# Expert rows transposed by VectorE as quarter rows, and x^T K summed over all tokens in place of V per token

## The chip, the core and the metric

The kernel is one launch on one core of a Trainium2 chip. The metric is the device time of that launch in microseconds (us). The engines of the core run side by side and meet through semaphores: TensorE (PE, with its weight loads as PEld), VectorE (DVE), ScalarE (ACT), GpSimd (POOL), and SyncE (SP), which issues most of the DMAs.

## The reference

It is a chain of four layers over 2048 tokens of 512 features, all float32. The change touches the second and the third.

```python
# layer 0, feed-forward: 16 experts, two per token, at most 256 rows per expert
buf = jnp.zeros((E, CAP, D), xt.dtype).at[e, posc].add(x_pairs)
g = jnp.einsum('ecd,eid->eci', buf, W1)
u = jnp.einsum('ecd,eid->eci', buf, W3)
h = silu(g) * u
out = jnp.einsum('eci,edi->ecd', h, W2)
y = (out[e, posc] * weight).reshape(T, K, D).sum(axis=1)
y = y + (silu(xt @ Ws1.T) * (xt @ Ws3.T)) @ Ws2.T        # the shared expert
```

with E = 16, CAP = 256, D = 512 and 352 hidden features. The third layer is a linear attention of 16 heads with 32 features each: Q, K and V are projections of the normalised rows x, K goes through a relu and is weighted with a decay per token, and each head needs two sums over all tokens, of K and of V K^T, before any output can be made. The layers around them, a gated linear attention before and a layer on 256 selected tokens after, are not changed.

## The kernel before

Tokens stand in 16 tiles of 128 partitions, in four blocks of four tiles. The phases run one after the other, each a block of engine programs with a barrier at its end: the gated attention, `route_and_shared` (router and the shared expert for blocks 0 to 2), `experts`, `linear_attention_sums`, `linear_attention`, `selected_layer`. There is no scheduler: each engine runs its own list in the order in which it is written, and waits on semaphores.

`route_and_shared` ends with POOL scattering each token's row to a DRAM tensor `expert_in`, expert after expert. When that is done, SP loads the 256 rows of experts 0 and 1 (line 784), each as two tiles of 128 rows by 512 features.

`experts` works through the 16 experts with two sets of buffers for rows and weights. For each, TensorE does gate and up (line 1028: three groups of hidden features, for each 4 + 4 matmuls with 256 columns), then turns the next expert's rows (line 1016: eight transposes of 128x128 into PSUM), then the down projection (line 1041: six matmuls with 512 columns). ScalarE applies the silu (line 1072), copies the turned rows out of PSUM (line 1064), copies the result out (line 1080) and stores it in `expert_out`. VectorE multiplies silu and up (line 1098). SP loads the next rows once they are turned and the next weights, one transfer for all three matrices, once the down projection is done (lines 990 and 993). A loop runs over pairs of experts. After expert 15 comes the shared expert for block 3 (lines 702 and 714), during which POOL gathers the first expert results (`take`, line 1135), VectorE adds them to the rows (`combine`, lines 1154 to 1158, with the statistics of the layer norm), POOL makes the root (`norm_scale`) and VectorE normalises (line 1167), before it adds the shared expert's output (line 746).

`linear_attention_sums` goes over the four blocks. For each, TensorE turns the normalised rows (line 1277), projects Q (line 1287) and, per tile, K and V (line 1294, four matmuls each); one tile later `add_tile` adds V^T K of that tile in PSUM (line 1267, four matmuls of 128x128). VectorE first combines and normalises all four tiles of the next block and then adds the biases of K (line 1325) and V (line 1331) tile by tile; ScalarE makes the relu with the decay (line 1254). POOL gathers the next block's expert results, adds an output bias to the rows (line 1215), multiplies Q with the decay (line 1219) and sums K (line 1230). At the end the K sum goes through four matmuls with ones (line 1302), and VectorE copies the diagonal blocks of both sums out (lines 1342 and 1343).

## Time and profile before

| | us |
|---|---|
| median of three runs (1205.86 to 1209.76) | 1207.91 |
| the profiled execution, own time | 1211.29 |
| its span, first to last instruction | 1209.1 |
| busy in the span: TensorE | 1091.7 |
| VectorE | 488.3 |
| ScalarE | 294.4 |
| POOL | 229.3 |

The profile is that of one execution; its times count from its first instruction. `experts` runs from about 345 to 644 us and `linear_attention_sums` from 644 to 835. Durations of matmuls overlap, as a matmul starts while the one ahead of it drains; what one costs is read from start to start.

### The profile page before, as it was taken

To read this page: it belongs to the slowest core of one execution; us is meant where nothing else is said; L and a number is where in the kernel's file an instruction comes from. 1 tells how busy PE (TensorE), PEld (TensorE's weight loads), DVE (VectorE), ACT (ScalarE), POOL (GpSimd) and SP (SyncE) were. 2 spreads that over 40 slices of the span, in tenths; PEclk is the share of its full clock that TensorE was granted. 3 is DMA by queue.
4 is the path that set the end of the run, shared out by engine and by line. 5 is a ranking of instruction groups with operands and counts; after the bars stand their busy time and mean duration, and the time that the engine had idled before them with its cause. 6 is when DMAs were issued, how large, how long until landed. Compare 5 with 4: busy or idle time off the path is not lost. (4 is left out here: it accounts for less than half of the span.)

```text
span 1209.1 us, 10964 instructions
## 1 busy us (share of the span) xinstructions
PE 1091.7 (90%) x3860; PEld 644.4 (53%) x3860; DVE 488.3 (40%) x954; ACT 294.4 (24%) x585; POOL 229.3 (19%) x254
## 2 busy tenths in 40 slices
PE   4889898999989999999999999998987439898998
PEld 2435443444457777777744545544333228674775
DVE  4596754545110000000026475401778726664000
ACT  2313131340011222221211112113663512343000
POOL 1111111000710000000026356331464310000000
PEclk9899997999989999999999999999898659899999
DMA  9600000030555555566343012000033354232340
GB/s 362 245 0 1 1 1 0 5 145 9 203 214 209 191 184 184 208 217 217 109 148 105 20 50 70 0 1 9 1 124 155 140 201 147 80 105 87 122 156 18
DMA packets 37291, 134.27 MB, mean 111 GB/s; under 512 B 4304, under 2 KB 4304, under 8 KB 34432
## 3 DMA queue, kind: packets, MB, share of 16 engines
q1 hardware_dynamic: 27088, 106.11, 24.4%
q0 software_dynamic: 5664, 18.35, 4.4%
q10 hardware_dynamic: 4496, 9.26, 2.0%
q8 instruction: 24, 0.39, 0.1%
q14 instruction: 19, 0.16, 0.0%
HBM read 95.69 MB, written 38.28 MB: 111 GB/s over the span
## 5 line engine op out<-in xcount | busy, mean ns | idle before, releaser
L1028 PE MATMUL ps<-arena 128*128 128x256 f32 (+1 forms) x768 | 170.4, 382 | 0.7 <-ACT arena L1064 0.7
L1028 PEld LDWEIGHTS ps<-arena 128*128 128x128 f32 (+1 forms) x768 | 140.3, 183 | 34.3 <-issue 7.2
L1098 DVE TENSOR_TENSOR arena<-ps,arena 128x256 f32<-128x256 f32 (+1 forms) x48 | 20.3, 423 | 245.9 <-ACT arena L1072 245.9
L1294 PE MATMUL ps<-xnt,arena 128*128 128x512 f32 x256 | 111.8, 592 | 0.0
L1989 PE MATMUL ps<-arena,xnt 128*128 128x256 f32 x448 | 106.0, 396 | 4.4 <-DVE arena L2146 2.8
L1989 PEld LDWEIGHTS ps<-arena,xnt 128*128 128x128 f32 x448 | 88.8, 200 | 21.4 <-issue 5.8
L1135 POOL DMA_INDIRECT arena<-expert_out,small x32 | 34.6, 1081 | 284.9 <-DMA expert_out<-arena 275.9
L1041 PE MATMUL ps<-arena 128*128 128x512 f32 (+1 forms) x192 | 85.1, 592 | 0.0
L702 PE MATMUL ps<-xnt,arena 128*128 128x512 f32 (+1 forms) x192 | 83.3, 593 | 0.0
L1294 PEld LDWEIGHTS ps<-xnt,arena 128*128 128x128 f32 x256 | 48.1, 190 | 57.4 <-issue 57.4
L1587 PE MATMUL ps<-arena 128*128 128x512 f32 x128 | 65.4, 655 | 13.2 <-DVE rows L1631 9.8
L702 PEld LDWEIGHTS ps<-xnt,arena 128*128 128x128 f32 (+1 forms) x192 | 34.7, 181 | 46.7 <-issue 46.6
L1154 DVE SCALAR_TENSOR_TENSOR rows<-arena,small,rows 128x512 f32<-128x512 f32 x32 | 51.6, 1611 | 17.4 <-DMA arena<-expert_out,small 16.8
L418 PE MATMUL ps<-arena 128*128 128x512 f32 x128 | 57.3, 596 | 1.0 <-ACT arena L362 1.0
L426 PE MATMUL ps<-arena,xnt 128*128 128x512 f32 x128 | 56.7, 595 | 0.0
L1041 PEld LDWEIGHTS ps<-arena 128*128 128x128 f32 (+1 forms) x192 | 35.3, 190 | 38.5 <-issue 34.6
L1287 PE MATMUL ps<-arena,xnt 128*128 128x512 f32 x128 | 55.6, 592 | 0.0
L1072 ACT ACTIVATE arena<-ps 128x256 f32<-128x256 f32 (+1 forms) x48 | 18.3, 382 | 146.9 <-PE ps L1028 146.9
L1587 PEld LDWEIGHTS ps<-arena 128*128 128x128 f32 x128 | 25.6, 209 | 50.9 <-issue 26.6
L843 POOL DMA_INDIRECT expert_in<-rows,small x32 | 31.4, 980 | 79.1 <-DVEq L893 69.7
L714 PE MATMUL ps<-arena 128*128 128x512 f32 (+1 forms) x96 | 41.9, 592 | 0.0
L426 PEld LDWEIGHTS ps<-arena,xnt 128*128 128x128 f32 x128 | 24.0, 190 | 31.7 <-issue 31.7
(300 smaller groups left out, 1448.6 us busy)
## 6 DMA issues: line engine op xcount, KB each, us to landing
arena<-in_w_expert_dram SPq DMA_DIRECT2D x16, 2176.0 KB, 9.0
xnt<-in_chunks_dram SPq DMA_DIRECT2D x48, 512.0 KB, 3.5
rows_kept<-rows SPq DMA_DIRECT2D x4, 2050.0 KB, 7.0
expert_in<-arena SPq DMA_DIRECT2D x1, 8192.0 KB, 33.5
arena<-expert_in SPq DMA_DIRECT2D x16, 512.0 KB, 10.4
expert_out<-arena ACTq DMA_DIRECT2D x16, 512.0 KB, 10.2
rows<-in_x_dram SPq DMA_DIRECT2D x4, 1024.0 KB, 15.8
out_dram<-arena SPq DMA_DIRECT2D x16, 256.0 KB, 2.0
```

The lines of the kernel that those rows point to most:

```text
L418: mm = pe.matmul(ps[:, i, :], ot[:, i % 2, j, :], w_og[:, j, :], start=False, stop=(j == KT - 1))
L426: pe.matmul(ps[:, i, :], xnt[n % 2][:, j, i * P:(i + 1) * P], w_ig[:, j, :], start=(j == 0), stop=False)
L702: mm = pe.matmul(k.ps[0:FROWS[m], inner.bank((what, n, m)), :], up[:, j, lo:lo + FROWS[m]], k.x2nt[n][:, j, :], start=(j == 0), stop=(j == ...
L714: mm = pe.matmul(k.ps[:, outer.bank(("down", n, i)), :], k.h_shared[n % 2][0:FROWS[m], m, i * P:(i + 1) * P], down[0:FROWS[m], m, :], star ...
L1028: mm = pe.matmul(ps[0:FROWS[m], up_bank[m], h * CAP:(h + 1) * CAP], up[:, j, lo:lo + FROWS[m]], k.xet[:, j, :], start=(j == 0), stop=(j == ...
L1041: mm = pe.matmul(ps[:, down_bank[a], :], k.he[0:FROWS[m], m, a * P:(a + 1) * P], down[0:FROWS[m], m, :], start=(m == 0), stop=(m == FM - 1))
L1135: pool.indirect_dma_start(out=k.taken[q % 8], out_offset=None, in_=k.expert_out[:, :], in_offset=bass.IndirectOffsetOnAxis(ap=k.take[slot] ...
L1154: dve.scalar_tensor_tensor(x, k.taken[q % 8], k.weight[slot][:, t:t + 1], x, ALU.mult, ALU.add).then_inc(k.combined["taken_used"], 1)
L1287: mm = pe.matmul(bank(("Q", n, m)), w_q[:, j, m * P:(m + 1) * P], xnt[n % 2][:, j, :], start=(j == 0), stop=(j == KT - 1))
L1294: mm = pe.matmul(bank((what, n, i)), xnt[n % 2][:, j, i * P:(i + 1) * P], w[:, j, :], start=(j == 0), stop=(j == KT - 1))
L1587: mm = pe.matmul(bank(("out", n, i)), out_t[n % 2][:, m, i * P:(i + 1) * P], kvo[:, m, :], start=(m == 0), stop=(m == KT - 1))
L1989: mm = pe.matmul(bank((what, i))[:, hh * SEL:(hh + 1) * SEL], chunk(what, i)[:, j, hh * P:(hh + 1) * P], ht[:, j, :], start=(j == 0), stop ...
```

## The change

It has two parts, and what they bring with them.

In `experts`, a row of 512 features is loaded as four quarters of 128 (`load_rows`): quarter g of a row goes to the 32 partitions from 32g on, so that 256 rows stand as eight groups of 32 rows. One VectorE instruction (`turn`) then transposes each 32x32 square in place of the eight transposes of TensorE and ScalarE's two copies. The features come out in another order over partitions, and the host lays the gate and up weights out in the same order (`quarters_first`). The transposed rows, silu and hidden rows get two buffers each, gate and up two sets of PSUM banks. TensorE does gate and up of expert e before the down projection of expert e-1; of the last block's shared expert, the first third goes ahead of the last down projection. Gate and up weights are loaded apart from the down weights. The loops over pairs are written out.

In `linear_attention_sums`, V is not made per token. Instead of V^T K, `add_tile` sums x^T K over all tokens in four whole banks (four matmuls with 512 columns per tile, straight from the normalised rows). At the end ScalarE and VectorE copy the four banks out, 16 matmuls of 128x128 multiply with W_v, and four more add V's bias times the K sum. K's bias additions stand between the next block's combinations on VectorE instead of behind them.

```diff
+def load_rows(k, sp, e, done):
+
+    rows = k.expert_in.rearrange("(e b i) (g d) -> e g i b d", b=XB, i=SUB, g=P // SUB)[e]
+    for g in range(P // SUB):
+        sp.dma_start(k.xe[e % 2][g * SUB:(g + 1) * SUB, :, :], rows[g]).then_inc(done, 16)
+
+
+def load_expert(k, sp, e, part, done):
+    lo, hi = (0, W_UP) if part == "up" else (W_UP, W_ALL)
...
             for e in range(2):
-                sp.dma_start(k.w_expert[e], io["w_expert"][e]).then_inc(k.w_in[e], 16)
+                load_expert(k, sp, e, "up", k.up_in[e])
+                load_expert(k, sp, e, "down", k.down_in[e])
             sp.wait_ge(k.given, 16 * 2 * NT)
             for e in range(2):
-                sp.dma_start(k.xe[e], k.expert_in[e * CAP:(e + 1) * CAP, :].rearrange("(a p) d -> p a d", p=P)
-                             ).then_inc(k.xe_in[e], 16)
+                load_rows(k, sp, e, k.xe_in[e])
...
-    turn_bank, up_bank, down_bank = (4, 5), (6, 7, 0), (1, 2)
...
+    up_bank, down_bank = [(4, 5, 6), (7, 0, 1)], (2, 3)
...
+            for e in range(NE):
+                if e + 2 < NE:
+                    sp.wait_ge(s["xt_out"], e + 1)
+                    load_rows(k, sp, e + 2, k.xe_in[e % 2])
+                    sp.wait_ge(s["gu_full"], FM * (e + 1))
+                    load_expert(k, sp, e + 2, "up", k.up_in[e % 2])
+                if 1 <= e < NE - 1:
+                    sp.wait_ge(s["down_full"], ST * e)
+                    load_expert(k, sp, e + 1, "down", k.down_in[(e + 1) % 2])
...
-            def turn(p):
-                for a in range(ST):
-                    for j in range(KT):
-                        mm = pe.transpose(ps[:, turn_bank[a], j * P:(j + 1) * P],
-                                          k.xe[p][:, a, j * P:(j + 1) * P], ident)
-                    mm.then_inc(s["turned"], 1)
...
+                    if e >= 2:
+                        pe.wait_ge(s["h_out"], FM * (e - 2) + m + 1)
...
+            def down(e):
+                p = e % 2
+                _, w = weights(k.w_expert[p])
+                pe.wait_ge(k.down_in[p], 16 * (e // 2 + 1))
...
-            pe.wait_ge(k.xe_in[0], 16)
-            turn(0)
-            each_pair(pe, body)
-            for m in range(FM):
+            up(0)
+            for e in range(1, NE):
+                up(e)
+                down(e - 1)
+            shared_up(k, pe, inner, last_block, 0)
+            down(NE - 1)
+            for m in range(1, FM):
                 shared_up(k, pe, inner, last_block, m)
...
-            for a in range(ST):
-                xt(a + 1, a)
-            each_pair(act, body)
+            silu(0)
+            for e in range(1, NE):
+                silu(e)
+                store(e - 1)
+            store(NE - 1)
...
+            def turn(e):
+                p = e % 2
+                dve.wait_ge(k.xe_in[p], 16 * quarters * (e // 2 + 1))
+                if e >= 2:
+                    dve.wait_ge(s["gu_full"], FM * (e - 1))
+                dve.transpose(k.xet[p].rearrange("p j (b i) -> p b j i", i=SUB),
+                              k.xe[p].rearrange("p b (j d) -> p b j d", d=SUB)).then_inc(s["xt_out"], 1)
+
+            turn(0)
+            turn(1)
+            for e in range(NE):
+                p = e % 2
...
+                if e + 2 < NE:
+                    turn(e + 2)
...
-        for i in range(BT):
-            tasks += [("K", n, i), ("V", n, i)]
-    ring = Ring(k.sem, "sums", [2, 3, 4, 5, 6, 7], tasks)
+        tasks += [("K", n, i) for i in range(BT)]
+    tasks += [("ksum",), ("vk",)]
+    ring = Ring(k.sem, "sums", [4, 5, 6, 7], tasks)
...
+            for j in (0, 2):
+                act.wait_ge(s["xk_full"], j + 1)
+                act.activation(xk[:, j, :], ps[:, j, :], ACT.Copy).then_inc(s["xk_act"], 1)
...
-                for m in range(KT):
-                    r = slice(m * P, (m + 1) * P)
-                    mm = pe.matmul(ps[:, 0, r], vt[:, t % 2, r], kt[:, t % 2, r], start=(t == 0 and m == 0),
-                                   stop=(t == NT - 1), skip_group_check=True)
-                mm.then_inc(s["kv_used"], 1)
+                for j in range(KT):
+                    mm = pe.matmul(ps[:, j, :], rows[:, t, D + j * P:D + (j + 1) * P], kt[:, t % 2, :],
+                                   start=(t == 0), stop=(t == NT - 1), skip_group_check=True)
+                    if t == NT - 1:
+                        mm.then_inc(s["xk_full"], 1)
...
-                    for what, w in (("K", w_k), ("V", w_v)):
-                        ring.free(pe, (what, n, i))
-                        for j in range(KT):
-                            mm = pe.matmul(bank((what, n, i)), xnt[n % 2][:, j, i * P:(i + 1) * P], w[:, j, :],
-                                           start=(j == 0), stop=(j == KT - 1))
-                        mm.then_inc(ring.filled, 1)
+                    ring.free(pe, ("K", n, i))
+                    for j in range(KT):
+                        mm = pe.matmul(bank(("K", n, i)), xnt[n % 2][:, j, i * P:(i + 1) * P], w_k[:, j, :],
+                                       start=(j == 0), stop=(j == KT - 1))
+                    mm.then_inc(ring.filled, 1)
                     if i:
                         add_tile(n * BT + i - 1)
...
+            ring.free(pe, ("ksum",))
             for m in range(KT):
-                mm = pe.matmul(ps[:, 1, m * DK:(m + 1) * DK], k_total[:, m * P:(m + 1) * P],
+                mm = pe.matmul(bank(("ksum",))[:, m * DK:(m + 1) * DK], k_total[:, m * P:(m + 1) * P],
                                c(k, "ones")[:, 0:DK], start=(m == 0), stop=True, skip_group_check=True)
-            mm.then_inc(s["k_full"], 1)
+            mm.then_inc(ring.filled, 1)
+            ring.free(pe, ("vk",))
+            for j in range(KT):
+                pe.wait_ge(s["xk_act" if j % 2 == 0 else "xk_dve"], j // 2 + 1)
+                for m in range(KT):
+                    r = slice(m * P, (m + 1) * P)
+                    pe.matmul(bank(("vk",))[:, r], w_v[:, j, r], xk[:, j, r], start=(j == 0 and m == 0), stop=False,
+                              skip_group_check=True)
+            for m in range(KT):
+                r = slice(m * P, (m + 1) * P)
+                mm = pe.matmul(bank(("vk",))[:, r], b_v[:, r], k_total[:, r], start=False, stop=True,
+                               skip_group_check=True)
+            mm.then_inc(ring.filled, 1)
...
-            def combine_and_norm(n):
-                for i in range(BT):
-                    combine(k, dve, n * BT + i)
-                normalise(k, dve, n)
+            def k_bias(n, i):
+                t = n * BT + i
+                ring.full(dve, ("K", n, i))
+                if t:
+                    dve.wait_ge(s["k_out"], t)
+                dve.tensor_tensor(k_biased, bank(("K", n, i)), b_k, ALU.add).then_inc(s["kb_out"], 1)
...
                 if n + 1 < NB:
-                    combine_and_norm(n + 1)
-                for i in range(BT):
...
+                    combine(k, dve, (n + 1) * BT)
+                    combine(k, dve, (n + 1) * BT + 1)
+                k_bias(n, 0)
+                if n + 1 < NB:
+                    combine(k, dve, (n + 1) * BT + 2)
+                k_bias(n, 1)
+                if n + 1 < NB:
+                    combine(k, dve, (n + 1) * BT + 3)
+                k_bias(n, 2)
+                if n + 1 < NB:
+                    normalise(k, dve, n + 1)
+                k_bias(n, 3)
+
+            for j in (1, 3):
+                dve.wait_ge(s["xk_full"], j + 1)
+                dve.tensor_copy(xk[:, j, :], ps[:, j, :]).then_inc(s["xk_dve"], 1)
...
+            for g in range(4):
+                r = slice(g * DK, (g + 1) * DK)
+                dve.tensor_copy(k.ksum[r, :, r], ksum[r, :, :])
+            ring.full(dve, ("vk",))
             for g in range(4):
                 r = slice(g * DK, (g + 1) * DK)
                 dve.tensor_copy(k.vk[r, :, r], vk[r, :, r])
-                dve.tensor_copy(k.ksum[r, :, r], ksum[r, :, :])
...
+    def quarters_first(w):
+
+        g = P // SUB
+        return np.ascontiguousarray(w.reshape(g, KT, SUB, w.shape[1]).transpose(0, 2, 1, 3).reshape(P, KT, -1))
```

The order of TensorE's list at the end of `experts`, the last two experts and the shared expert, before (arena is the on-chip buffer, ps is PSUM, xnt holds the normalised turned rows):

```order
L1028 MATMUL ps<-arena 128x256 x16
L1028 MATMUL ps<-arena 96x256 x8
L1016 MATMUL ps<-con,arena 128x128 x8
L1041 MATMUL ps<-arena 128x512 x6
L1028 MATMUL ps<-arena 128x256 x16
L1028 MATMUL ps<-arena 96x256 x8
L1041 MATMUL ps<-arena 128x512 x6
L702 MATMUL ps<-xnt,arena 128x512 x16
L702 MATMUL ps<-xnt,arena 96x512 x8
L714 MATMUL ps<-arena 128x512 x12
```

and now, where line 1031 is gate and up, 1046 down, 718 shared up and 730 shared down:

```order
L1046 MATMUL ps<-arena 128x512 x6
L1031 MATMUL ps<-arena 128x256 x16
L1031 MATMUL ps<-arena 96x256 x8
L1046 MATMUL ps<-arena 128x512 x6
L718 MATMUL ps<-xnt,arena 128x512 x8
L1046 MATMUL ps<-arena 128x512 x6
L718 MATMUL ps<-xnt,arena 128x512 x8
L718 MATMUL ps<-xnt,arena 96x512 x8
L730 MATMUL ps<-arena 128x512 x12
```

The transposes of line 1016 are gone, each down projection moved behind the next gate and up, and a third of shared up (line 718, eight matmuls) stands ahead of the last down projection.

SP's list around the border from `route_and_shared` to `experts`, before (the rows are the expert weights, the rows of experts 0 and 1, two branches at the blocks' border, and the attention weights):

```order
L781 DMA arena<-in_w_expert_dram 128x4352 x2
L784 DMA arena<-expert_in 128x2x512 x2
L775 UNCONDITIONAL_BRANCH
L982 UNCONDITIONAL_BRANCH
L985 DMA xnt<-in_w_attention_dram 128x6144
```

and now, from the second expert's weights on:

```order
L688 DMA arena<-in_w_expert_dram 128x2816
L688 DMA arena<-in_w_expert_dram 128x1536
L683 DMA arena<-expert_in 32x8x128 x8
L791 UNCONDITIONAL_BRANCH
L990 UNCONDITIONAL_BRANCH
L993 DMA xnt<-in_w_attention_dram 128x6144
```

Each load of rows is four issues, eight in all ahead of the border, and weights come in two parts.

VectorE's list in the first block of `linear_attention_sums`, from the last tile's combination on, before:

```order
L1154 SCALAR_TENSOR_TENSOR rows<-arena,small,rows 128x512 x2
L1157 BN_STATS small<-rows 128x6
L1158 BN_AGGR small<-small 128x2
L1167 TENSOR_SCALAR rows<-rows,small 128x512 x4
L1325 TENSOR_TENSOR arena<-ps,arena 128x512
L1331 TENSOR_TENSOR arena<-ps,arena 128x512
```

and now, from K's first bias on (line 1347 is K's bias, 1169 to 1173 a combination and its statistics, 1182 the normalisation):

```order
L1347 TENSOR_TENSOR arena<-ps,arena 128x512
L1169 SCALAR_TENSOR_TENSOR rows<-arena,small,rows 128x512 x2
L1172 BN_STATS small<-rows 128x6
L1173 BN_AGGR small<-small 128x2
L1347 TENSOR_TENSOR arena<-ps,arena 128x512
L1182 TENSOR_SCALAR rows<-rows,small 128x512 x4
L1347 TENSOR_TENSOR arena<-ps,arena 128x512
```

K's biases moved between the last two combinations and the normalisation, and V's additions are gone.

## Rows read from the trace of the kernel before

**Rows 1.** Busy time by stage: us, each engine's busy us, clock, DMA share, GB/s.

```profile
348.00:611.00 263.00, 263.00 (x1079) 189.19 (x1080) 20.31 (x48) 53.11 (x109) 0.00 (x0) 0.99 0.52 185
644.00:833.00 189.00, 187.46 (x584) 95.21 (x584) 83.14 (x92) 30.80 (x48) 89.89 (x81) 1.00 0.13 39
```

**Rows 2.** Timeline of PE, one expert: start, us to the last end, records.

```profile
410.48 5.32 PE L1041 MATMUL ps<-arena 128*128 128x512 f32 x12
415.63 10.52 PE L1028 MATMUL ps<-arena 128*128 128x256 f32 x48
425.99 1.04 PE L1016 MATMUL ps<-con,arena 128*128 128x128 f32 x8
426.87 5.32 PE L1041 MATMUL ps<-arena 128*128 128x512 f32 x12
```

**Rows 3.** Timeline of SP and PE at the start of the experts.

```profile
341.73 0.90 SPq L784 DMA_DIRECT2D arena<-expert_in  x2
344.50 0.34 SPq L985 DMA_DIRECT2D xnt<-in_w_attention_dram  x1
...
345.35 1.97 PE L1016 MATMUL ps<-con,arena 128*128 128x128 f32 x8 [4.94 <-DMA arena<-expert_in]
348.00 12.59 PE L1028 MATMUL ps<-arena 128*128 128x256 f32 x48 [0.69 <-ACT arena L1064]
```

**Rows 4.** Single microseconds; the clock is the column after POOL's.

```profile
351.00:352.00 1.00, 1.00 (x4) 0.73 (x4) 0.00 (x0) 0.00 (x0) 0.00 (x0) 0.50 0.97 418
...
837.00:838.00 1.00, 1.00 (x3) 0.48 (x2) 0.00 (x0) 0.90 (x2) 0.00 (x0) 0.50 0.69 137
```

**Rows 5.** Timeline of PE, POOL and DVE at the end of the experts.

```profile
611.48 20.76 PE L702 MATMUL ps<-xnt,arena 128*128 128x512 f32 x48
...
644.19 1.94 PE L1277 MATMUL ps<-con,rows 128*128 128x128 f32 x16 [1.64 <-PEq L980]
...
616.00 1.06 POOL L1135 DMA_INDIRECT arena<-expert_out,small  x1 [275.88 <-DMA expert_out<-arena]
...
625.20 1.00 POOL L1135 DMA_INDIRECT arena<-expert_out,small  x1 [0.30 <-issue]
...
626.26 1.54 DVE L1154 SCALAR_TENSOR_TENSOR rows<-arena,small,rows 128x512 f32<-128x512 f32 x2 [0.16 <-DVE arena L736]
...
628.66 1.51 DVE L1154 SCALAR_TENSOR_TENSOR rows<-arena,small,rows 128x512 f32<-128x512 f32 x2
...
639.42 1.91 DVE L1167 TENSOR_SCALAR rows<-rows,small 128x512 f32<-128x512 f32 x4 [1.46 <-POOL small L1145]
641.25 2.47 DVE L746 TENSOR_TENSOR rows<-ps,rows 128x512 f32<-128x512 f32 x4
```

**Rows 6.** Timeline of DVE and POOL in the first block of the sums.

```profile
656.54 10.15 DVE L1154 SCALAR_TENSOR_TENSOR rows<-arena,small,rows 128x512 f32<-128x512 f32 x1 [0.77 <-DMA arena<-expert_out,small]
...
656.67 4.58 POOL L1215 TENSOR_TENSOR rows<-rows,arena 128x512 f32<-128x512 f32 x4
```

**Rows 7.** Timeline of PE in the sums and at their end.

```profile
674.94 1.13 PE L1267 MATMUL ps<-arena 128*128 128x128 f32 x8 [1.34 <-DVE arena L1331]
...
729.30 1.05 PE L1267 MATMUL ps<-arena 128*128 128x128 f32 x8
730.19 7.03 PE L1294 MATMUL ps<-xnt,arena 128*128 128x512 f32 x16
...
835.48 5.37 PE L1569 MATMUL ps<-arena 128*128 128x512 f32 x8 [2.40 <-PEq L1194]
```

**Rows 8.** Groups of DVE instructions by line: busy us, mean ns, idle before.

```profile
L1098 DVE TENSOR_TENSOR arena<-ps,arena 128x256 f32<-128x256 f32 (+1 forms) x48 | 20.3, 423 | 245.9 <-ACT arena L1072 245.9
...
L572 DVE RECIPROCAL xnt<-xnt 128x512 f32<-128x512 f32 x4 | 13.4, 3352 | 0.1
```

**Rows 9.** A DMA queue's share of 16 engines, and a DMA issue's landing.

```profile
q10 hardware_dynamic: 4496, 9.26, 2.0%
...
arena<-expert_out,small POOLq DMA_INDIRECT x32, 3.8
```

More of the change, by code:

```diff
@@ L673, in weights @@
             a[:, W_UP:W_ALL].rearrange("p (a b) -> p a b", b=D))
+XB = CAP // SUB
+def load_rows(k, sp, e, done):
[4 more added lines that the diff above has]
+    lo, hi = (0, W_UP) if part == "up" else (W_UP, W_ALL)
+    sp.dma_start(k.w_expert[e % 2][:, lo:hi], k.io["w_expert"][e][:, lo:hi]).then_inc(done, 16)
 def expert_memory(k):
@@ L681, in expert_memory @@
     k.routing_at = put.at
-    k.xe = [put(ST, D) for _ in range(2)]
-    k.xet, k.he, k.silu_e = put(KT, CAP), put(FM, CAP), put(FM, CAP)
+    k.xe = [put(XB, P) for _ in range(2)]
+    k.xet = [put(KT, CAP) for _ in range(2)]
+    k.he, k.silu_e = ([put(FM, CAP) for _ in range(2)] for _ in range(2))
     k.ye = [put(ST, D) for _ in range(2)]
@@ L1010, in _, with up @@
         def _(pe):
[L1011 to L1023 removed]
+            def up(e):
+                p = e % 2
+                w, _ = weights(k.w_expert[p])
+                pe.wait_ge(k.up_in[p], 16 * (e // 2 + 1))
+                pe.wait_ge(s["xt_out"], e + 1)
                 for m in range(FM):
+                    if e >= 2:
+                        pe.wait_ge(s["h_out"], FM * (e - 2) + m + 1)
                     for h in range(2):
@@ L1027, in body @@
                             lo = h * FI + m * P
[L1028 to L1029 removed]
+                            mm = pe.matmul(ps[0:FROWS[m], up_bank[p][m], h * CAP:(h + 1) * CAP],
+                                           w[:, j, lo:lo + FROWS[m]], k.xet[p][:, j, :],
                                            start=(j == 0), stop=(j == KT - 1))
                     mm.then_inc(s["gu_full"], 1)
[L1032 to L1034 removed]
+            def down(e):
+                p = e % 2
+                _, w = weights(k.w_expert[p])
+                pe.wait_ge(k.down_in[p], 16 * (e // 2 + 1))
                 for a in range(ST):
[L1037 removed]
+                    if e:
+                        pe.wait_ge(s["y_used"], ST * (e - 1) + a + 1)
                     for m in range(FM):
                         if a == 0:
[L1040 to L1042 removed]
+                            pe.wait_ge(s["h_out"], FM * e + m + 1)
+                        mm = pe.matmul(ps[:, down_bank[a], :], k.he[p][0:FROWS[m], m, a * P:(a + 1) * P],
+                                       w[0:FROWS[m], m, :], start=(m == 0), stop=(m == FM - 1))
                     mm.then_inc(s["down_full"], 1)
[L1045 to L1048 removed]
+            up(0)
[5 more added lines that the diff above has]
+            for m in range(1, FM):
                 shared_up(k, pe, inner, last_block, m)
[L1051 removed]
+            pe.wait_ge(s["y_used"], ST * NE)
             for i in range(BT):
@@ L2213, in build @@
         k.attention_in = k.sem("attention_weights_in")
-        k.w_in, k.xe_in = ([k.sem(f"{n}{p}") for p in range(2)] for n in ("w_expert_in", "rows_in"))
+        k.up_in, k.down_in, k.xe_in = ([k.sem(f"{n}{p}") for p in range(2)]
+                                       for n in ("w_up_in", "w_down_in", "rows_in"))
         k.base_in = [k.sem(f"base_stored{i}") for i in range(2)]
@@ L2241, in rows_first, with expert @@
         return np.ascontiguousarray(w.reshape(-1, P, w.shape[1]).transpose(1, 0, 2))
-    def expert(w1, w3, w2):
-        up = np.concatenate([rows_first(w1.T), rows_first(w3.T)], axis=2).reshape(P, -1)
+    def quarters_first(w):
+        g = P // SUB
+        return np.ascontiguousarray(w.reshape(g, KT, SUB, w.shape[1]).transpose(0, 2, 1, 3).reshape(P, KT, -1))
+    def expert(w1, w3, w2, first=rows_first):
+        up = np.concatenate([first(w1.T), first(w3.T)], axis=2).reshape(P, -1)
         w2t = np.concatenate([w2.T, np.zeros((FM * P - FI, D), np.float32)], axis=0)
@@ L2275, in layout @@
     out["gate_b"] = f["L0_ffn_gate_b"]
-    out["w_expert"] = np.stack([expert(f["L0_ffn_W1"][e], f["L0_ffn_W3"][e], f["L0_ffn_W2"][e]) for e in range(NE)])
+    out["w_expert"] = np.stack([expert(f["L0_ffn_W1"][e], f["L0_ffn_W3"][e], f["L0_ffn_W2"][e], quarters_first) for e in range(NE)])
     return out
```

115 lines of the change are left out of this document (35 added, 80 removed).

## The prediction

> **What bounds the kernel now.** I read the busy time of each engine by stage first. In the stretch from the first expert matmul to the last, TensorE is busy for all 263.00 us of 263.00, at a granted clock of 0.99, while VectorE works 20.31 us, ScalarE 53.11 us and the DMA engines have a share of 0.52. In the stretch of the attention sums TensorE is busy 187.46 of 189.00 us [rows 1]. Both stages that the change touches are therefore bounded by TensorE, and a microsecond taken from TensorE there is a microsecond of the span unless a new wait takes its place. The timeline of TensorE then gives the size of the work. One expert takes 410.48 to 426.87, 16.39 us: twelve records of the down projection 5.15 (to 415.63), 48 records of gate and up 10.36 (to 425.99), eight transposes 0.88 (to 426.87) [rows 2]. A record's own duration overlaps its neighbour, so I count from start to start: a record with 512 columns costs 5.15/12 = 0.429 us, one with 256 columns 0.216. Each float32 matmul leaves two such records, a transpose one. In the sums a tile's V^T K, eight records with 128 columns, costs 729.30 to 730.19, 0.89 us or 0.111 a record [rows 7].
>
> **Experts: transposes off TensorE.** The 16 turns become 16 instructions on VectorE. TensorE loses 0.88 us in each of experts 1 to 15, **-13.2 us**; expert 0's turn belongs to the start, below. ScalarE also loses its two copies per expert. With the next expert's gate and up ahead of this expert's down projection, the wait for the hidden rows that the transposes covered is covered by 10.36 us or 5.15 us of matmuls instead. What now must hide is the new work on VectorE, one transposition of 128x1024 per expert. No row has it. VectorE's product over 256 columns takes 423 ns [rows 8]; scaled by elements (four times) that is 1.7 us, and 0.42 if the size cost nothing. The dearest plain instruction, the reciprocal, takes 3352 ns for 512 columns, so 6.7 us for 1024 [rows 8]. I take 1.2, near the product, from which a part of the 423 ns does not grow with columns. It starts when gate and up of the expert before last are done and is needed only after two more projections, some 20 us, so either end is hidden in the loop. The loads get more room too: rows for expert e+2 go out when down of e-2 is done, and VectorE wants them 10.36 us later and TensorE 20 us after that.
>
> Where the Trainium skill speaks against it: "VectorE: DVE Perf Modes", section "The three transpose paths", puts a 128x128 bf16 transpose at 390 ns on TensorE and 311 on VectorE in 32x32 blocks only, and its rules for kernel authors choose TensorE when the result may go to PSUM. Here TensorE is the engine without idle time [rows 1], so that choice would keep the 13.2 us; and by eight times 311 ns a turn would be an estimated 2.5 us, which would make the sum 1.3 us worse, at the start alone.
>
> **The quarter rows.** A load of rows is now four issues of 512-byte pieces, 1024 pieces instead of 256 of 2 KB. The queue of ScalarE's stores moves 2 KB packets: 2.0% of 16 engines' 1209.1 us over 4496 packets is 86 ns each [rows 9]. A 512-byte piece is then between 21 ns (by bytes) and 86 ns (no cheaper than a whole row). The loop has 0.52 x 263/16 = 8.5 us of DMA per expert; at the dear end 768 more packets over 16 engines add 4.1, and 12.7 is still under the 15.51 us of the new period. So I cost it at nothing there.
>
> **The start of the experts** has no cover. SP issues eight row loads where it issued two in 0.90 us [rows 3], 3.6 us, and the next block began 1.87 us after the last of them (342.63 to 344.50), so it begins at 347.2 instead. The rows of expert 0, issued by 343.5, should be there by then: the old ones landed 3.6 us after their issue. Turn 1.2 plus a semaphore 0.2 puts the first matmul at 348.6 against 348.00: **+0.6**. TensorE is then idle from 340.4 to 348.6 with no transposes in between. In the trace the clock is at 0.50, which is 1.2 GHz and not 2.4, still at 351 to 352, following 4.94 us of idleness, and the first 48 records of gate and up took 12.59 us instead of 10.52, 2.07 lost [rows 2 to 4]. After 2.40 us of idleness before 835 the clock is at 0.50 as well [rows 4, 7]. [...]
>
> **The end of the experts.** Call the end of the last down projection T; it is 611.48 now [rows 5]. The shared projection of the last block follows, 72 records to 642.55, and 1.64 us later the sums begin. A third of shared up (6.87 us) now goes ahead of T. POOL's gathers begin 4.5 us after T (616.00), the last is issued 9.2 us later (625.20) [rows 5], and a gather lands after 3.8 us [rows 9], so the last row arrives at T+17.5. VectorE needs 2.40 for a tile's two combinations and statistics (626.26 to 628.66), of which some 1.7 come after its last row: T+19.2, or T+19.6 with the tile before it. POOL's root takes 1.46, the normalisation 1.91 and four additions 2.47 [rows 5]: T+25.5, and 0.5 for the block's end. TensorE itself ends at T+24.0. The chain through VectorE is now some 2.0 us behind TensorE instead of 1.64: **+0.4**. The last hidden rows stand behind tiles 0 and 1 on VectorE: the fourth gather, issued at T+8.4, lands at T+12.2, the tile is done at T+14.0, and the hidden rows at T+14.8; shared down wants them after shared up (32 records, 13.7) and four records more, T+15.4. If TensorE's 2.0 us of idleness there brings the low clock, as 2.40 us did and 1.64 did not, up to 1.7 is lost: half of it, **+0.8**.
>
> **The sums.** Per tile V's four matmuls go (8 records, 3.43 us), V^T K goes (0.89), and four x^T K matmuls with 512 columns come (8 records, 3.43): 16 x 0.89 = **-14.2**. The wait of 1.34 us in the first block [rows 7] (1.6 from start to start) goes, because K's bias no longer stands behind all four combinations, and with V's additions some 0.2 before the last tile: **-1.8**. At the end come 16 matmuls W_v and 4 of the bias, 40 records at 0.111: **+4.4**. The copies of x^T K are hidden: three of four fall under the last tile and the K sum, the fourth under the first 2.7 us of W_v. Of the eight small copies that fill most of the 2.40 us before the next stage [rows 7], four stay behind the last matmul: **-1.0**. Sum -12.6. A block shrinks to 1.75 + 13.73 + 13.73 + 13.73 = 42.9 us. In it VectorE needs 9.6 us for four tiles at 2.40, 1.9 for the normalisation [rows 5] and four K biases, with the statistics complete some 29 us into the block and the normalised rows due at 42.9.
>
> **Sum.** -13.2 + 0.6 + 0.5 + 0.4 + 0.8 - 12.6 = -23.5. The profiled execution took 1211.29 us, so it would take 1187.8; it lies 3.4 above the median of the three runs, 1207.91, and against that I forecast **1184.4**, 1.9% faster.
>
> **Rivals.**
> (a) A dear start. At 86 ns a packet expert 0's rows need 5.5 us on the queue, and a turn may take up to 6.7: 2 plus 5.5 us more. One of them or both give 1186 to 1192. For it: no row shows either cost. Against: it falls once. 0.12.
> (b) VectorE held by POOL in the sums. One combination stands at 10.15 us, where two take 1.54 elsewhere, while POOL runs its additions and products from 656.67 on [rows 5, 6]. The third combination now stands ahead of K's second bias; held for 9.4 us, that bias comes 14.3 us after K's first tile, when TensorE wants it at 10.3: 4 us in each of three blocks, 1196. Against: in a 42.9 us block the first two combinations end near 10, POOL runs from 11 to 21, and the third begins at 23.5; only the first block brushes it, for 2 us that are covered. The Trainium skill, "GPSIMD Engine Reference", section "Specifications", calls POOL's SBUF interfaces shared with VectorE, which that row agrees with. 0.08.
> (c) The change does not do what it says in the experts: a load or a bank wait takes up the 0.88 and the period stays 16.4, 1197.6. The spare time of 5 to 20 us per step speaks against it. 0.04.
> (d) Slower than before: quarter rows that make the loop DMA-bound. The period would have to pass 15.51 + 23.5/15 = 17.1 us, so a piece would have to cost 156 ns, nearly two whole rows. At 172 ns the period is 18.1 and the time 1223. 0.04.
>
> **Numbers.** The forecast has 0.72, with a range of its own of 1180 to 1188. Taking in (a) gives **1179 to 1192**, with 0.8. A measurement here can tell about 0.3%, 3.6 us: faster 0.95 (the forecast, a, b and c), the same 0.01 (a, b and c at once, +24 us), slower 0.04 (d).
>
> **What would show it.** The start of one expert's first matmul to the next should be 15.5 us with no idle time on TensorE, the transposition about 1.2 us with VectorE otherwise idle; the first expert matmul at 348 to 350; the sums 178.6 us from their first transpose to the next stage's first matmul instead of 191.3, with no wait for K's bias; the stages after that unchanged. A period of 16 or more, a wait of TensorE for a transposition or for K, or a combination of 10 us in front of a bias would prove me wrong, and so would a tail after the last tile of much more than 6.9 us.

## Result and profile after

The changed kernel takes **1190.18 us** (median of four runs, 1181.92 to 1192.39) against 1207.01 for the kernel before on the same chip (four runs, 1205.86 to 1209.76): ratio 0.9844, 95% interval 0.9812 to 0.9876, so 1.6% less time. The forecast was 1184.4 with a range of 1179 to 1192. The profiled execution took 1190.39 with a span of 1188.6, so 20.5 us less of span than before, where the sum had 23.5.

Busy time by stage comes first again; columns as in [rows 1].

```profile
350.00:608.00 258.00, 257.87 (x977) 180.38 (x978) 37.70 (x63) 36.87 (x80) 0.00 (x0) 0.99 0.62 191
610.00:638.00 28.00, 23.93 (x52) 9.46 (x50) 15.31 (x27) 1.19 (x2) 9.79 (x10) 0.94 0.45 152
638.00:818.00 180.00, 177.95 (x498) 85.60 (x499) 53.72 (x89) 32.00 (x50) 89.65 (x82) 1.00 0.14 41
```

In the first and the third stretch TensorE is as full as in [rows 1], and both are shorter. The middle one lies between the two rows of [rows 1]: at the end of the experts TensorE idles 4 of 28 us, at a clock of 0.94.

TensorE's timeline over one expert (start, us to the last end, records) answers to [rows 2]:

```profile
404.38 5.32 PE L1046 MATMUL ps<-arena 128*128 128x512 f32 x12
409.54 10.52 PE L1031 MATMUL ps<-arena 128*128 128x256 f32 x48
419.90 5.32 PE L1046 MATMUL ps<-arena 128*128 128x512 f32 x12
```

The period is 404.38 to 419.90, 15.52 us; the transposes are gone and nothing stands in their place, neither a wait nor a gap. The start of the experts, in the timelines of SP, VectorE and TensorE, answers to [rows 3]:

```profile
343.31 3.79 SPq L683 DMA_DIRECT2D arena<-expert_in  x8
348.69 0.35 SPq L993 DMA_DIRECT2D xnt<-in_w_attention_dram  x1
...
348.74 1.25 DVE L1101 STREAM_TRANSPOSE arena<-arena 128x1024 f32<-128x1024 f32 x1 [5.93 <-PEq L185]
...
350.13 12.16 PE L1031 MATMUL ps<-arena 128*128 128x256 f32 x44 [8.05 <-DVE arena L1101]
```

SP needs 3.79 us for eight issues; the turn follows at the block's start, and the first matmul comes after 8.05 us of idleness (7.59 us before: two idle pieces, 4.94 and 0.69, and the transposes between them). Among VectorE's groups by line, as in [rows 8], a turn has a mean of 1232 ns:

```profile
L1101 DVE STREAM_TRANSPOSE arena<-arena 128x1024 f32<-128x1024 f32 x16 | 19.7, 1232 | 6.3 <-PEq L185 5.9 <-DMA arena<-expert_in 0.4
```

The end of the experts is where the forecast went wrong. The timelines of SP, POOL, VectorE and TensorE, against [rows 5]:

```profile
611.41 0.33 SPq L1007 DMA_DIRECT2D arena<-in_b_k_dram  x1
...
612.74 0.43 SPq L1007 DMA_DIRECT2D arena<-in_decay_row_dram  x1
...
612.21 1.06 POOL L1150 DMA_INDIRECT arena<-expert_out,small  x1 [270.51 <-DMA expert_out<-arena]
...
621.39 1.50 POOL L1150 DMA_INDIRECT arena<-expert_out,small  x1 [0.30 <-issue]
...
621.27 1.54 DVE L1169 SCALAR_TENSOR_TENSOR rows<-arena,small,rows 128x512 f32<-128x512 f32 x2 [5.75 <-DMA arena<-expert_out,small]
...
626.04 0.67 DVE L752 TENSOR_TENSOR arena<-ps,arena 96x512 f32<-96x512 f32 x1
...
637.36 0.69 DVE L762 TENSOR_TENSOR rows<-ps,rows 128x512 f32<-128x512 f32 x1 [0.48 <-PE ps L730]
...
607.76 13.90 PE L718 MATMUL ps<-xnt,arena 128*128 128x512 f32 x32
621.50 1.88 PE L730 MATMUL ps<-arena 128*128 128x512 f32 x4
626.76 10.56 PE L730 MATMUL ps<-arena 96*128 96x512 f32 x20 [3.39 <-DVE arena L752]
638.52 1.94 PE L1296 MATMUL ps<-con,rows 128*128 128x128 f32 x16 [1.20 <-PEq L988]
```

T, the end of the last down projection, is 607.76. The first gather is issued 4.45 us later, as forecast. But the first combination starts 13.5 us after T, waiting for a DMA, and the last hidden rows (626.04) stand behind tiles 0 and 1 in VectorE's list. TensorE waits 3.39 us for them. Its next 20 records take 10.56 us where 20 at 0.429 are 8.6: the granted clock there is 0.50, 1.2 GHz instead of 2.4, as it was after the long gap at the start (the first row is at the start of the experts, the second in shared down; the clock stands behind POOL's column):

```profile
354.00:355.00 1.00, 1.00 (x4) 0.73 (x4) 0.00 (x0) 0.00 (x0) 0.00 (x0) 0.50 1.03 442
...
628.50:631.00 2.50, 2.50 (x4) 0.94 (x4) 2.40 (x5) 0.00 (x0) 0.00 (x0) 0.50 0.00 0
```

From T to the sums 30.76 us pass, 26.0 were forecast. What the gathers met: their landing times (line of the gathers, the eight of this place), the landing of the decay row that SP issues among them (DMA issues of 595 to 650: size, median to landing), and the DMA share (last column but one) while they are under way:

```profile
DMA to landing us min/median/max: 4.4/6.6/9.0
...
arena<-in_decay_row_dram SPq DMA_DIRECT2D x1, 1024.0 KB, 7.8
...
616.00:620.00 4.00, 4.00 (x11) 1.55 (x10) 0.00 (x0) 0.59 (x1) 2.99 (x3) 1.00 1.01 385
```

The sums, in TensorE's timeline against [rows 7], and VectorE's two additions for the third tile of the next block, the ones beside POOL's products, against [rows 6]:

```profile
660.89 3.60 PE L1283 MATMUL ps<-arena,rows 128*128 128x512 f32 x8
...
811.15 3.82 PE L1329 MATMUL ps<-arena,xnt 128*128 128x128 f32 x32
814.81 1.06 PE L1333 MATMUL ps<-arena 128*128 128x128 f32 x8
817.39 3.67 PE L1606 MATMUL ps<-arena 128*128 128x512 f32 x8 [1.53 <-PEq L1209]
...
658.50 2.92 DVE L1169 SCALAR_TENSOR_TENSOR rows<-arena,small,rows 128x512 f32<-128x512 f32 x2
```

No wait is left in them. From 638.52 to 817.39 they take 178.87 us (191.29 before). The gap behind them is 1.53 us instead of 2.40, and the next stage's eight records take 3.67 instead of 5.37: the low clock that followed this gap before is gone.

### The profile page after: what moved, and what is told of

The parts are those of the page before. It is cut to its first block and busy times, and to the rows that moved or that the text cites. A ratio compares the mean times of both kernels' runs of the same rounds, so it can differ in the third digit from the quotient of the medians.

```text
span 1188.6 us, 10274 instructions
## 1 busy us (share of the span) xinstructions
PE 1067.3 (90%) x3644; PEld 620.6 (52%) x3644; DVE 475.2 (40%) x956; ACT 278.6 (23%) x555; POOL 229.3 (19%) x254
## 5 line engine op out<-in xcount | busy, mean ns | idle before, releaser
L2026 PE MATMUL ps<-arena,xnt 128*128 128x256 f32 x448 | 102.6, 386 | 4.1 <-DVE arena L2183 2.8
L2026 PEld LDWEIGHTS ps<-arena,xnt 128*128 128x128 f32 x448 | 86.3, 194 | 20.3 <-issue 5.8
L1283 PE MATMUL ps<-arena,rows 128*128 128x512 f32 x128 | 57.4, 592 | 0.0
L1312 PE MATMUL ps<-xnt,arena 128*128 128x512 f32 x128 | 56.9, 592 | 0.0
L1347 DVE TENSOR_TENSOR arena<-ps,arena 128x512 f32<-128x512 f32 x16 | 11.0, 690 | 92.6 <-PE ps L1312 92.4
L426 PEld LDWEIGHTS ps<-arena,xnt 128*128 128x128 f32 x128 | 24.0, 190 | 31.7 <-issue 31.7
```

The source lines that it names most:

```text
L426: pe.matmul(ps[:, i, :], xnt[n % 2][:, j, i * P:(i + 1) * P], w_ig[:, j, :], start=(j == 0), stop=False)
L1283: mm = pe.matmul(ps[:, j, :], rows[:, t, D + j * P:D + (j + 1) * P], kt[:, t % 2, :], start=(t == 0), stop=(t == NT - 1), skip_group_check ...
L1312: mm = pe.matmul(bank(("K", n, i)), xnt[n % 2][:, j, i * P:(i + 1) * P], w_k[:, j, :], start=(j == 0), stop=(j == KT - 1))
L2026: mm = pe.matmul(bank((what, i))[:, hh * SEL:(hh + 1) * SEL], chunk(what, i)[:, j, hh * P:(hh + 1) * P], ht[:, j, :], start=(j == 0), stop ...
```

## Experiments

TensorE's work up to `experts` and after the sums is the same in all kernels but one, and still lasts differently from execution to execution: the first expert matmul comes at 343.94 us in one kernel and at 350.13 in another behind the same gap of 8.05. So the kernels are compared by stage, in one profiled execution of each, each stage the difference of two starts in TensorE's timeline: *experts* from the first gate and up to T, *end* from T to the first transpose of the sums, *sums* from there to the next stage's first matmul, *rest* to the end of the span.

| us | first matmul | experts | end | sums | rest | median (runs) |
|---|---|---|---|---|---|---|
| before | 348.00 | 263.48 | 32.71 | 191.29 | 373.6 | 1207.01 (4) |
| after | 350.13 | 257.63 | 30.76 | 178.87 | 371.2 | 1190.18 (4) |
| e1 later biases | 346.62 | 257.87 | 26.39 | 180.55 | 367.9 | 1181.11 (4) |
| e2 hidden rows first | 346.65 | 257.87 | 30.61 | 180.63 | 369.7 | 1188.30 (4) |
| e3 experts alone | 349.63 | 257.59 | 29.75 | 191.72 | 370.1 | 1200.42 (4) |
| e4 sums alone | 346.60 | 264.43 | 32.73 | 178.87 | 373.4 | 1193.89 (4) |
| e5 four turns | 353.52 | 257.36 | 29.43 | 180.56 | 373.6 | 1196.28 (1) |
| e6 rows twice | 343.94 | 257.95 | 29.97 | 180.55 | 367.7 | 1181.85 (1) |
| e7 early third, later biases | 349.60 | 251.34 | 26.24 | 178.87 | 369.6 | 1177.81 (4) |
| e8 order of before | 349.55 | 257.57 | 30.64 | 178.87 | 374.4 | 1192.78 (1) |

Beside e1 to e4 the kernel before took 1210.86 us, beside e5 to e8 1207.02 (seven runs each). *Experts* holds the shared expert's first third, 6.87 us, wherever the changed `experts` runs, except in e7.

*End* and *sums* have to be read together, as the low clock falls into one or the other. In the changed kernel and e8 waits of 3.39 and 3.27 us ahead of shared down bring it there (20 records in 10.56 us), and *sums* is 178.87. In e3, e5 and e6 waits of 2.95, 2.65 and 3.17 at that place do not (20 records in 8.86 us); the low clock comes behind a gap of 2.32 ahead of the sums, and *sums* is 1.7 longer in e5 and e6. e1 and e2 have no such wait and meet it at the sums; before, e4 and e7 do not meet it at either place.

**e1: the biases loaded behind the gathers.** Theory: the gathers are late because SP's broadcasts stand ahead of them on the DMA engines. Rival: eight gathers of scattered rows take that long by themselves.

```diff
-            for p in range(2):
-                sp.wait_ge(k.y_stored[p], 16 * (NE // 2))
+            for i in range(8):
+                sp.wait_ge(k.taken_in[i], 16)
             for to, what in ((k.b_k, "b_k"), (k.b_v, "b_v"), (k.b_o, "b_o"), (k.decay_row, "decay_row")):
```

> SyncE issues the loads of the three biases and the decay row only when all eight gathers of the experts' rows have landed. Theory A (the gathers are late because 1.75 MB of broadcasts stand ahead of them on the same DMA engines): the gathers land about 4 us after their issue in place of 4.4 to 9.0, the first combination starts about 8.5 us after the last expert's down product (13.5 before this edit), TensorE's wait of 3.39 us before the shared down product is gone, and from that product's end to the start of the sums 26 us pass in place of 30.76: about 1185 us for the kernel. Theory B (eight gathers of scattered rows take that long by themselves): they still land 6 to 9 us after their issue, the wait stays near 3.4 us, 30 to 31 us pass, about 1190 us. A further outcome: the biases or the decay row land too late and the first block of the sums waits for them, which gives some of it back.

The gathers' landing, the DMA share at the place of the row above, VectorE's first combination, and TensorE:

```profile
DMA to landing us min/median/max: 3.5/3.7/4.2
...
616.00:620.00 4.00, 4.00 (x11) 1.66 (x10) 3.43 (x6) 0.00 (x0) 3.39 (x3) 1.00 0.63 168
...
612.76 0.75 DVE L1169 SCALAR_TENSOR_TENSOR rows<-arena,small,rows 128x512 f32<-128x512 f32 x1 [0.51 <-DMA arena<-expert_out,small]
...
604.49 13.90 PE L718 MATMUL ps<-xnt,arena 128*128 128x512 f32 x32
618.23 10.47 PE L730 MATMUL ps<-arena 128*128 128x512 f32 x24
630.88 2.68 PE L1296 MATMUL ps<-con,rows 128*128 128x128 f32 x16 [2.18 <-PEq L988]
633.35 14.88 PE L1306 MATMUL ps<-arena,xnt 128*128 128x512 f32 x32
```

The theory holds: 3.7 us instead of 6.6, the first combination at T+8.3, shared down in one piece without a wait, *end* 26.39 instead of 30.76. No block of the sums waits for a late bias. Its expectation left one thing out, which the prediction had counted by half: after a gap of 2.18 us the sums now begin at the low clock (2.68 us for the transposes instead of 1.94, 14.88 for Q instead of 13.90), and *sums* takes 1.68 more. In the stages that the edit touches 2.7 us are won. The medians differ by 9.1; the other 6.4 lie in *first matmul* and *rest*, which no line of the edit touches. From 80 to 200 us, long before the edit, the granted clock was 0.91 in the changed kernel's profile and 0.94 in e1's, and one of the changed kernel's own four runs took 1181.92; why the untouched stages came out lower is not settled. The ratio to before is 0.9753 (0.9729 to 0.9778).

**e2: VectorE's list turned round.** If the hidden rows' place behind tiles 0 and 1 were the fault, moving them would do as much as e1.

```diff
             for m in range(FM):
                 shared_hidden(k, dve, inner, last_block, m, shared, m)
-                if m:
-                    for i in range(2 * (m - 1), 2 * m):
-                        combine(k, dve, i)
+            for i in range(BT):
+                combine(k, dve, i)
```

> VectorE makes all three of the shared expert's hidden pieces of the last block before its first combination of gathered rows. Theory A (TensorE's 3.39 us wait is only the visible end of a late chain of VectorE, which begins when the gathers land): the wait before the shared down product is gone, but the last addition ends nearly as late, since the combinations still begin at the gathers' landing; from the last expert's down product to the sums 29 to 30.5 us in place of 30.76, the kernel 1188 to 1190. Theory B (the order of VectorE's queue alone is at fault): the whole 3.4 to 4.8 us come back, 26 to 27.4 us, the kernel about 1186.

```profile
618.25 10.47 PE L730 MATMUL ps<-arena 128*128 128x512 f32 x24
635.13 3.65 PE L1295 MATMUL ps<-con,rows 128*128 128x128 f32 x16 [6.40 <-PEq L988]
```

The wait ahead of shared down is gone, and comes back as 6.40 us behind it: *end* is 30.61, 0.15 less (29 to 30.5 were expected), and the sums begin at the low clock, so they take 180.63. The 3.39 us were only where VectorE's late chain first showed; the chain starts when rows land. Ratio 0.9813 (0.9789 to 0.9837).

**e3 and e4: each half alone.** e3 takes the functions of the sums and their memory from the kernel before, e4 takes them from the changed one and the rest from before. The core of e3's edit:

```diff
-        tasks += [("K", n, i) for i in range(BT)]
-    tasks += [("ksum",), ("vk",)]
+        for i in range(BT):
+            tasks += [("K", n, i), ("V", n, i)]
```

> The experts' rows turned by VectorE as in the changed kernel, the memory and the sums as in the kernel before. If the two parts add: 13.15 us from sixteen experts of 15.51 in place of 16.33, less 0.46 and 0.43 at the start and 4.9 at the end of the experts, so 7 to 9 us faster than before (about 1199), and the sums stay at 191.3 us. If the biases' loads that this change brings are what delays the gathers, this version (which loads the value bias there as before) should have a shorter end of experts than 30.76 us, nearer 26, and be 12 us faster.

> The sums over x^T K and the memory as in the changed kernel, the experts as in the kernel before. If the two parts add: the sums take 178.9 us in place of 191.3, the later stages some 1.6 to 2.4 us less, and the experts 16.33 us each; 12 to 15 us faster than before (about 1194). If the delayed gathers come with this part, the gathers land late here too, but the shared up product of the last block still stands beside them as before and little shows.

Landing of the gathers in e3, and in TensorE's timeline most of shared down and the sums' start and end; then the sums' start and end in e4:

```profile
DMA to landing us min/median/max: 4.1/6.3/8.6
...
625.78 8.86 PE L730 MATMUL ps<-arena 96*128 96x512 f32 x20 [2.95 <-DVE arena L752]
636.97 2.91 PE L1292 MATMUL ps<-con,rows 128*128 128x128 f32 x16 [2.32 <-PEq L988]
...
828.69 5.37 PE L1584 MATMUL ps<-arena 128*128 128x512 f32 x8 [2.39 <-PEq L1209]
```

```profile
643.76 1.94 PE L1281 MATMUL ps<-con,rows 128*128 128x128 f32 x16 [1.65 <-PEq L980]
...
822.63 3.67 PE L1591 MATMUL ps<-arena 128*128 128x512 f32 x8 [1.53 <-PEq L1194]
```

e4's sums take 178.87 us, exactly those of the changed kernel, and e3's 191.72. In e3 the way from the end of the stage before (341.51) to the sums shrinks by 8.3 us (303.78 to 295.46): the experts' half is worth 8.3, the sums' 12.4. The changed kernel shows 7.3 (303.78 to 296.44) and 12.4, so 19.8, about one less than the halves together: its low clock falls into shared down, that of e3 into the sums, which take 191.72 there. The gathers are late in e3 too, so the new sums are not to blame. The old sums have the same biases loaded there, and in the kernel before the eight gathers were late as well, beside 20.76 us of shared up that hid it [rows 5]:

```profile
DMA to landing us min/median/max: 3.8/6.1/8.3
```

The ratios, 0.9901 (0.9873 to 0.9929) and 0.9854 (0.9831 to 0.9877), multiply to 0.976 and not to 0.984; whole times carry the spread of the untouched stages.

**e5 and e6: how much room the turn and its rows have.**

```diff
+                for again in range(3):
+                    k.chain["dve"](dve, dve.transpose(k.xet[p].rearrange("p j (b i) -> p b j i", i=SUB),
+                                                      k.xe[p].rearrange("p b (j d) -> p b j d", d=SUB)))
```

> Every transposition on VectorE is done four times, so a turn takes about 5 us in place of 1.25. Theory (the turn lies beside some 20 us of other work in the loop and on the path only at the start): the period of an expert stays 15.51 us, and only the first expert's matmul comes 3.75 us later; some 4 us more in all, with the longer low clock behind it. Rival (the turn is near the path in the loop too, by the rows' arrival or a bank): a wait appears in each expert, up to 3.75 us, 15 to 60 us more.

```diff
                     sp.wait_ge(s["gu_full"], FM * (e + 1))
+                    sp.wait_ge(k.xe_in[(e + 1) % 2], 16 * quarters * (2 * ((e + 1) // 2) + 1))
+                    rows = k.expert_in.rearrange("(e b i) (g d) -> e g i b d", b=XB, i=SUB, g=quarters)[e + 2]
+                    for g in range(quarters):
+                        sp.dma_start(k.again[g * SUB:(g + 1) * SUB, :, :], rows[g]).then_inc(k.xe_in[e % 2], 16)
                     load_expert(k, sp, e + 2, "up", k.up_in[e % 2])
```

> From expert 2 on each expert's rows are loaded twice, the second time into memory that nothing reads then, and VectorE waits for both. 1024 more pieces of 512 bytes per expert; at some 46 ns each (the share of the queue of the loads rose by 396 us of one engine for 12288 more packets, and they were not four times as many bytes) that is 2.9 us more on each of the 16 DMA engines per expert. Theory (the loop has spare DMA time): the DMA share in the loop rises from 0.62 to about 0.8, and the period stays 15.51 us. Rival (pieces are so dear or so slow to issue that the loop is near its bound): the period rises above 15.6 us, with TensorE waiting for weights or rows.

In e5 the first matmul waits longer, and nothing else does (TensorE's timeline; busy time of 360 to 600):

```profile
353.52 21.81 PE L1031 MATMUL ps<-arena 128*128 128x256 f32 x90 [12.00 <-DVE arena L1104]
...
360.00:600.00 240.00, 240.00 (x933) 169.85 (x932) 88.44 (x104) 35.90 (x77) 0.00 (x0) 1.00 0.62 190
```

The gap grows by 3.95 us, 8.05 to 12.00. VectorE works 88 of 240 us in the loop and *experts* stays (257.36). For e6, the loop's busy time and the loads' queue (packets, MB, share of 16 engines), first of the changed kernel, then of e6:

```profile
360.00:592.65 232.65, 232.65 (x908) 165.31 (x907) 36.03 (x61) 34.39 (x75) 0.00 (x0) 1.00 0.64 196
...
q1 hardware_dynamic: 18259, 38.05, 55.4%
```

```profile
360.00:592.65 232.65, 232.65 (x895) 163.14 (x894) 36.33 (x59) 35.09 (x75) 0.00 (x0) 1.00 0.72 227
...
q1 hardware_dynamic: 32601, 44.97, 63.2%
```

TensorE stays full. 14342 more packets cost 7.8% of 16 engines in 232.65 us, 290 us, 20 ns each; the expectation's 46 ns, and with it the share of 0.8, was too high for rows read a second time. The loop is far from bound by the quarter rows.

**e7: fill the idle start as well.** On top of e1 the first third of shared up goes ahead of the experts, into TensorE's 8 us of idleness. The core:

```diff
+            shared_up(k, pe, inner, NB - 1, 0)
...
-            shared_up(k, pe, inner, last_block, 0)
             down(NE - 1)
```

> On top of the later loads of the biases, the first third of the last block's shared up product moves from the end of the experts into TensorE's idle time ahead of the first expert. Theory A (at the end of the experts the gathers bound it: the first can only be issued 4.4 us after the last expert, eight issues on GpSimd follow 1.3 us apart, and the statistics and the addition behind the last landing): from the last expert's down product to the sums still 26 us pass, TensorE waits 7 to 9 us there, and the start loses or gains little, so 1181 to 1183 as with the later loads alone. Theory B (TensorE's matmuls bound it): 6.87 us go there and some 3 come back at the start, so about 1177.

```profile
349.60 23.96 PE L1035 MATMUL ps<-arena 128*128 128x256 f32 x96 [4.00 <-DVE arena L1104]
...
600.94 13.90 PE L718 MATMUL ps<-xnt,arena 128*128 128x512 f32 x32
...
627.18 1.94 PE L1298 MATMUL ps<-con,rows 128*128 128x128 f32 x16 [2.04 <-PEq L992]
```

Theory B was right in what it takes out and gives back. Theory A rested on a slip: in the changed kernel that third already stands ahead of T, so moving it takes nothing from *end*, which stays at 26.24, but nearly all of its 6.87 us from *experts* (251.34 against 257.87), and the wait of 7 to 9 us that it expected ahead of the sums is 2.04. The first matmul comes 2.98 us later. With a gap of 2.04 us instead of 2.18 ahead of the sums the low clock does not come, and *sums* is 178.87 again. From the end of the stage before to the end of the sums e7 takes 5.4 us less than e1 (467.5 against 472.9). Its median is the lowest, **1177.81 us**, but its ratio, 0.9755 (0.9730 to 0.9779), is that of e1, 0.9753: beside e1 the kernel before was slower too (1210.86 against 1207.02), so the whole times do not tell the two apart, and the gain is read from the stages alone.

**e8: the order of before.** Each down projection directly behind its own gate and up, the turns on VectorE.

```diff
...
-            for e in range(1, NE):
+            for e in range(NE - 1):
                 up(e)
-                down(e - 1)
+                down(e)
...
```

> Each expert's down product follows its own gate and up products, as in the kernel before, with the rows turned by VectorE as in the changed kernel: the transposes are away, and so is the next expert's gate and up product that covers the way to the hidden rows. Theory A (the way from the last gate and up product of an expert through ScalarE and VectorE to the third hidden piece takes some 1.3 us, and TensorE wants that piece after two other matmul pairs of the down product, so the order was not needed): the period stays 15.5 to 15.7. Theory B (the order is what makes the transposes' removal worth anything): TensorE waits about 1 us per expert, the period is 16.3 or more, and 13 us are lost.

```profile
349.55 12.96 PE L1031 MATMUL ps<-arena 128*128 128x256 f32 x48 [8.14 <-DVE arena L1099]
362.35 5.32 PE L1046 MATMUL ps<-arena 128*128 128x512 f32 x12
367.51 7.72 PE L1031 MATMUL ps<-arena 128*128 128x256 f32 x35
```

Theory A holds: the down projection follows without a wait, and *experts* is 257.57. The second buffers and banks of the change stay in e8; with them, the 13 us come from taking the transposes off TensorE, and not from the new order.

## Why the prediction was right or wrong

**Experts, -13.2: right.** *Experts* went from 263.48 to 257.63 with 6.87 us more in it, and 0.43 of that is the clock at its start: -13.15. The turn took 1.23 us of the 1.2 chosen between 0.42 and 6.7, and e5 shows that in the loop even four turns, some 5 us, cost nothing. By the Trainium skill, "VectorE: DVE Perf Modes", "The three transpose paths", it would have been an estimated 2.5; the trace has half of that.

**Quarter rows at nothing: right.** A piece costs 20 ns in e6, just under the 21 to 86 allowed, and 46 by the comparison in its expectation; even 1024 more of them per expert leave TensorE full.

**Start, +0.6: right; +0.5 for the clock: near it by luck.** The gap is 8.05 us where 340.4 to 348.6 was forecast, +0.46. No run shows the 0.5 that the sum has for the clock. The changed kernel's first two gate and up products lost 2.50 us, 0.43 more than the 2.07 before; but e4, which has the start of before, lost 3.0, and e1 2.7, so 0.43 is within what one start differs by from execution to execution.

**Sums, -12.6: right.** -12.42, and the forecast 178.6 us came out as 178.87. The terms hold one by one: from the first Q matmul of a block to that of the next, the first block takes 42.95 us in place of 48.10 and the second 42.95 in place of 46.52, and the gap behind the sums shrank by 0.87 where 1.0 was forecast. The third tile's two additions took 2.92 us instead of 1.54 while POOL ran, the brush that rival (b) described, and no bias was late. What was left out: with the gap behind the sums down to 1.53 us, the low clock that [rows 4] show at 837 goes too, another 1.7 (5.37 to 3.67).

**End of the experts, +0.4 and +0.8: wrong.** The step that failed is "a gather lands after 3.8 us" [rows 9]. That is the median of 32 gathers, most of them beside the sums, where the DMA share is 0.13. At this place SP issues 1.75 MB of broadcasts within a microsecond of the first gather, the DMA engines are full from 614 to 623 us, and the gathers took 4.4 to 9.0. So the first combination came at T+13.5, the hidden rows at T+18.9 instead of T+14.8, TensorE waited, and the wait brought the low clock with it: +4.92 where 1.2 had been counted. With the landing put right (e1: 3.7 us) the rest of that step holds: 26.39 us against 26.0, a gap of 2.18 against 2.0, and a low clock at the sums of 1.68, of which half of 1.7 had been taken. The trace before had the delay in it, 3.8/6.1/8.3 us for the same eight gathers, without effect while 20.76 us of matmuls stood beside it. The change took away a third of that cover.

The first row landed at about the time that the decay row did (612.74 + 7.8 = 620.5; the combination began at 621.27). The Trainium skill, "DMA: Bandwidth & Descriptors", "Queues, rings and completion order", has it that a DMA engine takes its queues in turn, packet by packet, and that a completion's increment lands only after all earlier writes of that engine, across its queues. The landing agrees with both; no run here tells them apart.

**The size.** The span shrank by 3.0 us less than the sum: 3.7 from the end of the experts, 1.7 from stages ahead of the change that were longer in this execution (340.41 to 342.08), against 2.4 from the stages behind it, most of it the clock after the sums. Another 3.2 lie in the reference: the profiled execution of before was 3.4 above its median, that of after 0.2. The time outside the span gives 0.4 back, which makes the 5.8 between 1184.4 and 1190.18. So the time lies outside the forecast's own range of 1180 to 1188, and inside 1179 to 1192 only because that was widened for rival (a), a dear start, which did not come: the late end of the experts used up that room instead, and that there was enough of it is luck. One of the four runs, 1192.39, is outside the wider range too.

## What to carry to other kernels

When a change moves work out of a stretch, look at what that work was hiding, and read each wait's price at its own place: a median over the whole kernel hid a gather that takes twice as long beside a burst of loads. Loads that nothing needs yet belong behind transfers on which the chain rests. A wait that disappears can come back further on if the chain behind it is late (e2), so follow the chain to its first late event.

## What the runs showed of the hardware

Ahead of the sums the clock came down after TensorE's gaps of 2.18, 2.32 and 6.40 us and not after 1.64, 1.65 and 2.04 (nor after 1.20, where it had just been low and come back); between e7 and e1 a gap 0.14 longer cost 1.68 us more. Ahead of shared down it came down after 3.27 and 3.39 us and not after 2.65, 2.95 and 3.17, so no single length of gap separates the two in these runs. VectorE's transposition of 128x1024 float32 in 32x32 squares takes 1232 ns, 1.2 ns a column, where a product over 256 columns with one operand in PSUM takes 424, 1.7 ns a column.
